# Depthwise-separable convolution of k and v on half blocks, with the raw grids loaded twice

### Which function is being tuned?

```python
qkv = conv1x1(group_norm(x), w_qkv)              # 3 x 8 channels for each of 32 heads
agg = conv5x5_per_channel(qkv, w_dw)             # pad 2
agg = conv1x1_grouped(agg, w_pw, groups=96)      # 8 -> 8 channels in each group
q, k, v = split(concat([qkv, agg]))              # 64 "heads": 32 direct, 32 convolved
q, k = relu(q), relu(k)
kv = einsum('bgnd,bgne->bgde', k, pad_with_ones(v))
out = einsum('bgnd,bgde->bgne', q, kv)
x = x + conv1x1(out[..., :-1] / (out[..., -1:] + 1e-15), w_proj)
# second layer: x = x + conv3x3(quantised group_norm(x), quantised weight) + bias
```

### What does the change do?

The 5 x 5 window of an output block touches four blocks. Output rows and columns that reach into the neighbour block use only some of its positions, so kernel rows for the others are zero. For k and v, partitions now hold 8 positions (half a block in y) of two neighbour grids, shifted by one block in x against each other (2 shifts x 8 positions x 8 channels = 128). The 4 neighbour blocks become 4 products of this kind, and two of them reach only half of the output positions, so they have 64 moving columns in place of 128:

```diff
+    HALVES = ((0, 0, 2, 0, 128), (1, 1, 0, 0, 128), (1, 0, 4, 0, 64), (0, 1, 0, 64, 64))
...
                         for u in range(4):
                             img, s = u // 2, u % 2
-                            for i, (dy, dx) in enumerate(SHIFTS):
-                                x = [view(X[odd][kind], ((2 * (2 * m + img) + part) * 2 + dx) * SHIFTED
-                                          + (8 * s + dy) * BLOCKS, (1, 128)) for part in range(2)]
-                                ins = matmul_pairs(nc, ps(kind, m)[:, u * 128:(u + 1) * 128], x, kernels(kind, dy, dx),
-                                                   i == 0, i == 3)
+                            for i, (which, row, tap, c, n) in enumerate(HALVES):
+                                x = [view(X[odd][kind], ((2 * (2 * m + img) + part) * 2 + which) * SHIFTED
+                                          + (8 * s + row) * BLOCKS, (1, 128)) for part in range(2)]
+                                w = [view(W5[odd][kind], part * (TW // 2) + tap * 4 * D, (1, n)) for part in range(2)]
+                                ins = matmul_pairs(nc, ps(kind, m)[:, u * 128 + c:u * 128 + c + n], x, w, i == 0, i == 3)
```

The raw grids of k and v are each loaded twice as much (two halves, each at two shifts), into one buffer in place of two, so a head's load waits until the head before it is split; q keeps two buffers:

```diff
-        P = [{k: sb(f"P{k}{i}", [128, NB, GRID], f32) for k in KIND} for i in range(2)]
+        P = {k: sb(f"P{k}", [128, 2, NB * GRID], f32) for k in KIND}
...
-                def load_grids(odd, h, kind, again=True):
+                def load_q(odd, h, again=True):
                     if again:
-                        sp.wait_ge(split[kind].sem, split[kind].at(h - 2, 3))
-                    sp.dma_start(P[odd][kind][:], dview(K.grids, (KIND[kind] * HEADS + h) * (D * POS * NB * GRID),
-                                                        (NB * GRID, POS), (POS * NB * GRID, D), (1, NB * GRID)))\
-                        .then_inc(p_in[odd][kind].sem, 16)
+                        sp.wait_ge(split["q"].sem, split["q"].at(h - 2, 3))
+                    sp.dma_start(P["q"][:, odd, :], dview(K.grids, grid_at("q", h), (HEADS * 64 * NB * GRID, 2),
+                                                          (NB * GRID, 64), (1, NB * GRID)))\
+                        .then_inc(q_in[odd].sem, 16)
+
+                def load_halves(kind, h, again=True):
+                    if again:
+                        sp.wait_ge(split[kind].sem, split[kind].at(h - 1, 3))
+                    n = NB * GRID - 1
+                    for which in range(2):
+                        sp.dma_start(P[kind][:, which, 0:n],
+                                     dview(K.grids, grid_at(kind, h) + which * (HEADS * 64 * NB * GRID),
+                                           (1, 2), (NB * GRID, 64), (1, n))).then_inc(p_in[kind].sem, 16)
...
                     if further:
-                        for kind in KIND:
-                            load_grids(odd, h + 2, kind)
-                    store(odd, h)
+                        load_q(odd, h + 2)
+                    if further:
+                        load_halves("v", h + 2)
+                    store(odd, h, 0)
+                    if further:
+                        load_halves("k", h + 2)
+                    store(odd, h, 1)
```

```diff
-                    sp.dma_start(dview(K.grids, place * (128 * POS * NB * GRID) + b * GRID,
-                                       (POS * NB * GRID, 128), (NB * GRID, POS), (1, GRID)),
-                                 view(G[T % 3], 0, (GRID, POS), (1, GRID))).then_inc(g_stored[T % 3].sem, 16)
+                    for pos in positions:
+                        up = (BLK - 1 - pos // BLK) * BLK + pos % BLK
+
+                        sp.dma_start(dview(K.grids, ((place // 2 * 2 + up // 8) * HEADS + place % 2 * 16) * (64 * NB * GRID)
+                                           + up % 8 * (D * NB * GRID) + b * GRID,
+                                           (64 * NB * GRID, 16), (NB * GRID, D), (1, GRID)),
+                                     view(G[T % 3], pos * GRID, (1, GRID))).then_inc(g_stored[T % 3].sem, 16)
...
-                        if i % NCH == NCH - 1:
-                            store_grid(b, i // NCH)
-                    for T in range(3, 6):
+                        if i >= NCH:
+                            store_grid(b, i // NCH - 1, (2 * (i % NCH), 2 * (i % NCH) + 1))
+                    for T in range(2, 6):
                         store_grid(b, T)
```

More of the change, by code:

```diff
@@ L179, in phase_direct @@
         q_relu = signal("q_relu", 16)
-        g_stored = [signal(f"g_stored{i}", 2, 16) for i in range(3)]
+        g_stored = [signal(f"g_stored{i}", 2 * POS, 16) for i in range(3)]
         tk_full, tv_full = signal("tk_full", 2 * NG), signal("tv_full", 2 * NG)
@@ L236, in load_x, with store_grid @@
                         .then_inc(x_in[n].sem, 16)
-                def store_grid(b, T):
-                    wait_grid(sp, b, T * NCH + NCH - 2)
-                    wait_grid(sp, b, T * NCH + NCH - 1)
+                def store_grid(b, T, positions=range(POS)):
+                    if positions[0] == 0:
+                        wait_grid(sp, b, T * NCH + NCH - 2)
+                        wait_grid(sp, b, T * NCH + NCH - 1)
                     place = (T % 2) * 2 + T // 2 if T < 4 else T
-                    sp.dma_start(dview(K.grids, place * (128 * POS * NB * GRID) + b * GRID,
-                                       (POS * NB * GRID, 128), (NB * GRID, POS), (1, GRID)),
-                                 view(G[T % 3], 0, (GRID, POS), (1, GRID))).then_inc(g_stored[T % 3].sem, 16)
+                    for pos in positions:
[4 more added lines that the diff above has]
+                                     view(G[T % 3], pos * GRID, (1, GRID))).then_inc(g_stored[T % 3].sem, 16)
                 def load_xr(b, n):
@@ L301, in _ @@
                 for s in g_stored:
-                    sp.wait_ge(s.sem, s.at(NB - 1, 1))
+                    sp.wait_ge(s.sem, s.at(NB - 1, 2 * POS - 1))
                 for s in pad_stored:
@@ L894, in signal @@
             return signals[-1]
-        P = [{k: sb(f"P{k}{i}", [128, NB, GRID], f32) for k in KIND} for i in range(2)]
-        W5 = [{k: sb(f"W5{k}{i}", [128, 2 * TW], f16) for k in KIND} for i in range(2)]
+        P = {k: sb(f"P{k}", [128, 2, NB * GRID], f32) for k in KIND}
+        W5 = [{k: sb(f"W5{k}{i}", [128, 2 * TW if k == "q" else TW], f16) for k in KIND} for i in range(2)]
         Q16 = [sb(f"Q16{i}", [128, NB, 2, NBLK], f16) for i in range(2)]
@@ L903, in phase_conv @@
         X = [{k: sb(f"X{k}{i}", [128, NB, 2, 2, SHIFTED], f16) for k in KIND} for i in range(2)]
-        p_in = [{k: signal(f"p_in_{k}{i}", 1, 16) for k in KIND} for i in range(2)]
-        w_in = [{k: signal(f"w_in_{k}{i}", BLK, 16) for k in KIND} for i in range(2)]
-        q_stored = [signal(f"q_stored{i}", NB, 16) for i in range(2)]
+        p_in = {k: signal(f"p_in_{k}", 2, 16) for k in "kv"}
+        q_in = [signal(f"q_in{i}", 1, 16) for i in range(2)]
+        PARTS = {"k": 2, "v": 2, "q": 1}
+        w_in = [{k: signal(f"w_in_{k}{i}", PARTS[k], 16) for k in KIND} for i in range(2)]
+        q_stored = [signal(f"q_stored{i}", 2, 16) for i in range(2)]
         zeroed = signal("zeroed", 2)
@@ L925, in rows_of_blocks, with wait_grids @@
         def rows_of_blocks(kind, odd, i, part):
-            half, dx = i // 2, i % 2
-            return view(X[odd][kind], ((half * 4 * 2 + part) * 2 + dx) * SHIFTED,
+            half, which = i // 2, i % 2
+            return view(X[odd][kind], ((half * 4 * 2 + part) * 2 + which) * SHIFTED,
                         (4 * SHIFTED, 4), (BLOCKS, GW), (1, BLOCKS))
         def grid_rows(kind, odd, i):
-            half, dx = i // 2, i % 2
-            return view(P[odd][kind], half * 4 * GRID + dx, (GRID, 4), (GW, GW), (1, BLOCKS))
+            half, which = i // 2, i % 2
+            at = odd * NB * GRID + which if kind == "q" else which * NB * GRID
+            return view(P[kind], at + half * 4 * GRID, (GRID, 4), (GW, GW), (1, BLOCKS))
+        def wait_grids(e, kind, odd, use, h):
+            if kind == "q":
+                e.wait_ge(q_in[odd].sem, q_in[odd].at(use, 0))
+            else:
+                e.wait_ge(p_in[kind].sem, p_in[kind].at(h, 1))
         with nc.Block() as block:
@@ L953, in store @@
[L953 to L959, removed]
+                    at = (KIND[kind] * HEADS + h) * (32 * 2 * EROW)
@@ new lines, in load_kernels @@
+                    if kind == "q":
+                        sp.dma_start(W5[odd]["q"][:], dview(K.kern5, at, (4 * D, BLK), (2 * EROW, 32), (EHALF, 4),
+                                                            (1, TW // 2))).then_inc(w_in[odd]["q"].sem, 16)
+                    else:
+                        for dx in range(2):
+                            sp.dma_start(W5[odd][kind][dx * 64:(dx + 1) * 64, :],
+                                         dview(K.kern5, at + (1 - dx) * EHALF + 2 * 4 * D,
+                                               (4 * D, 2), (2 * EROW, 32), (EROW, 2), (1, TW // 2)))\
```

(64 more changed lines are left out.)

14 lines of the change are left out of this document (5 added, 9 removed).

### What does the profiler show before the change?

The page is one execution under the profiler, slowest core; times in us unless marked ns, Lnnn a source line. Parts: engine busy times, 40 slices in busy tenths (PEclk is TensorE's granted clock), DMA queues, the critical chain, the costliest instruction groups (busy, mean ns, idle before and its releaser), DMA issues. The chain is left out here.

```text
span 3243.1 us, 72706 instructions
## 1 busy us (share of the span) xinstructions
PE 3033.4 (94%) x28192; PEld 2067.9 (64%) x28192; DVE 1947.0 (60%) x3459; ACT 1396.7 (43%) x2097; POOL 1241.3 (38%) x848
## 2 busy tenths in 40 slices
PE   3999999999999996999999999999967999999999
PEld 1566565655666665888888888888853555555454
DVE  7665665656666553454455445445457788777773
ACT  2636455454636344554555554555412222222220
POOL 4133131404123124544544554554454443544430
PEclk9999999999999998999999999999968999999999
DMA  6585756666584558666676676676333333433331
GB/s 200 173 253 142 212 173 189 186 176 196 143 255 123 178 165 193 165 160 146 160 166 145 153 169 147 162 166 145 91 119 111 128 120 112 145 130 130 114 115 72
DMA packets 310029, 504.95 MB, mean 156 GB/s; under 512 B 20528, under 2 KB 203952, under 8 KB 297392
## 3 DMA queue, kind: packets, MB, share of 16 engines
q1 hardware_dynamic: 309680, 500.09, 55.3%
HBM read 277.06 MB, written 222.95 MB: 154 GB/s over the span
## 5 line engine op out<-in xcount | busy, mean ns | idle before, releaser
L1696 PE MATMUL bank<-o_XQ,o_w 128*128 128x512 f16 x2304 | 517.6, 383 | 4.3 <-POOL o_XQ L1346 4.0
L994 POOL TENSOR_TENSOR c_Xv<-c_Pv,c_Xv 128x1088 f16<-128x1088 f32 x128 | 275.5, 2186 | 542.2 <-ACT c_Xv L1012 542.2
L1696 PEld LDWEIGHTS bank<-o_XQ,o_w 128*128 128x128 f16 x2304 | 225.1, 98 | 274.1 <-issue 10.0
L116 PE MATMUL bank<-c_W5k,c_Xk 128*128 128x128 f16 x2048 | 354.0, 220 | 23.0 <-DVE c_Xk L1049 18.0
L116 PE MATMUL bank<-c_W5v,c_Xv 128*128 128x128 f16 x2048 | 352.1, 220 | 4.0 <-issue 4.0
L117 PE MATMUL bank<-c_W5k,c_Xk 128*128 128x128 f16 x2048 | 354.0, 220 | 0.0
L118 PE MATMUL bank<-c_W5k,c_Xk 128*128 128x128 f16 x2048 | 354.0, 220 | 0.0
L117 PE MATMUL bank<-c_W5v,c_Xv 128*128 128x128 f16 x2048 | 352.1, 220 | 0.0
L118 PE MATMUL bank<-c_W5v,c_Xv 128*128 128x128 f16 x2048 | 352.1, 220 | 0.0
L116 PE MATMUL bank<-d_XH,d_wqh 128*128 128x512 f16 x768 | 294.5, 384 | 29.8 <-DVE d_XL L523 12.5
L117 PE MATMUL bank<-d_XH,d_wql 128*128 128x512 f16 x768 | 294.1, 383 | 0.0
(11 more groups left out here) (179 smaller groups left out, 8136.4 us busy)
## 6 DMA issues: line engine op xcount, KB each, us to landing
grids<-d_G SPq DMA_DIRECT2D x48, 2312.0 KB, 12.0
c_Pk<-grids SPq DMA_DIRECT2D x32, 1156.0 KB, 8.5
c_Pv<-grids SPq DMA_DIRECT2D x32, 1156.0 KB, 13.6
c_Pq<-grids SPq DMA_DIRECT2D x32, 1156.0 KB, 17.6
d_X<-xp SPq DMA_DIRECT2D x32, 1024.0 KB, 13.5
d_XR<-xp SPq DMA_DIRECT2D x64, 512.0 KB, 4.3
x1a<-d_XR SPq DMA_DIRECT2D x64, 512.0 KB, 5.8
qconv<-c_Q SPq DMA_DIRECT2D x256, 128.0 KB, 6.5
```

The costliest lines, as they stand in the source:

```text
L116: nc.tensor.matmul(out, wh, mh, start=start, stop=False)
L994: pool.tensor_tensor(rows_of_blocks(kind, odd, i, 1), grid_rows(kind, odd, i), rows_of_blocks(kind, odd, i, 0), ALU.subtract).then_inc(spl ...
L1696: ins = nc.tensor.matmul(ps(("c", i))[:], w1[:, tap * 2 + kt, mt * 128:(mt + 1) * 128], view(XQ[par], kt * PADW * PADW + (8 * n + tap // 3 ...
```

### What were the times without the change?

| | |
|---|---|
| median of 3 runs | 3237.57 us |
| the profiled execution's own time | 3244.9 us |
| its span in the trace | 3243.1 us |
| TensorE busy over the span | 3033.4 us (94%) |
| VectorE, ScalarE, GpSimd busy | 1947.0, 1396.7, 1241.3 us |
| DMA, all queues, over the span | 504.95 MB, 156 GB/s |
| matmuls of the k and v convolution (three lines, k and v) | 12,288 of 28,192 |
| mean granted TensorE clock | 0.976 |

### What did the forecast say?

TensorE was taken to bound the convolution stage: from 34.6 to 30.3 us a head, 32 x 4.3 is 138 us saved, less 8 us at the edges, giving 3108 us, 8 times in 10 between 3070 and 3180 us.

### Did it help?

The edit cost 89.1% of the run time.

| | before | after |
|---|---|---|
| median | 3237.24 us (4 runs, 3236.14 to 3247.27) | 6129.07 us (4 runs, 6126.05 to 6135.92) |
| span of the profiled execution | 3243.1 us | 6128.6 us |

The ratio is 1.8912 (95% interval 1.8882 to 1.8943): the change made the kernel 89% slower. The prediction was 3108 us.

A forecast was written before the change was run, and what follows sets the result against it.

The forecast's parts named there:

- TensorE needs 29.3 us a head: Convolution stage: 64 columns for half of 384 k and v matmuls save 5.3 us a head, leaving 29.3 us.
- About 236 GB/s when full: DMA in the convolution stage: full engines move about 236 GB/s, so a head's 7.5 MB take 31.8 us.
- Strongest way to the other side, 3290 us: Convolution stage: late single-buffer loads behind full DMA engines stall TensorE; 36 us a head, 3290 us; slower at all: 0.07.
- 30.3 us a head: Convolution stage: the time taken for each head, saving 32 x 4.3, or 138 us.
- the discount: Convolution stage DMA: a head needs less than 31.8 us as the small pieces become fewer; no size given.
- follow: Convolution stage: VectorE, ScalarE and GpSimd, busy about half of it, keep up with a faster TensorE.
- 8 us together: Longer start of the convolution stage, 16 stores per grid in the direct stage and output-stage split reads cost 8 us.

### Why was the prediction wrong?

**The main cause.** The changed grid loads have a source whose slowest dimension is 2, and such a transfer goes through 2 of the 16 DMA engines. In the idle time of the convolution stage the DMA share is 0.13 at 54 GB/s. With the same loads re-cut into transfers of 64 rows, same bytes and same buffers, the kernel took 3418.69 us in place of 6129.07. A count of the bytes on those two engines nearly closes: 5 x 1.18 MB of grids at 54 GB/s are 110 us a head, and the k and v kernels (0.26 MB), half of the q kernels (slowest dimension 4, so 0.13 MB if they use four engines) and an eighth of the stores add some 10 us by estimate. That is 119 of the 123.7 us a head. The kernel before, with its grid loads cut into transfers of two positions and no part of the change, rose from 3239 to 4562 us.

The Trainium skill states this rule on its page "DMA: Bandwidth & Descriptors", section "Why a DMA increments its semaphore by 16 and not by 1": the number of engines is the largest one up to 16 that divides the slowest dimension (other than 1) of both sides, and from SyncE it is the lowest-numbered engines that are taken. The traces agree: a share of 0.125 by the rule, 0.13 measured, and many small loads of two positions did not get beyond 0.13 while they were alone. Which two engines they are no trace here shows, only that separate loads share them.

**"TensorE needs 29.3 us a head": the pace was right, the head was not.** Matmuls of 64 columns start every 0.028 us, as was taken from 16-column matmuls, and those of 128 beside them every 0.057. The work of a head is shorter by 5.0 us, which leaves 29.6; the prediction had 5.3 (its own 192 x 0.027 is 5.2). In the changed kernel nothing of it shows, as TensorE waits in some 70% of the stage, and the granted clock falls to 0.50 (the level of 1.2 GHz) in the waits.

**"About 236 GB/s when full": the step that failed.** The prediction let the 7.5 MB of a head move in 31.8 us at this rate. The rate came from a kernel whose grid loads have 16 as slowest dimension, and was applied to transfers without looking at their shape. It was right for those that do spread: with the grid loads in transfers of 64 rows and the kernel loads in transfers of 32 the stage ran at 214 GB/s and a share of 0.92, 233 when full. For the grid loads as the change writes them the rate is 54 GB/s, and a head took 123.7 us. The diff showed it: a leading dimension of 2 in the loads of k, v and q, of 2 and 4 in those of the kernels, where 16 positions or 32 rows had stood.

**"Strongest way to the other side, 3290 us": right in kind, far off in size.** The split does wait for late loads and TensorE for the split, as that sentence had it, but the reason is two engines and not sixteen full ones, and the price is 89 us a head and not 1.4. The kernel with every load spread took 3295.8 us, close to the 3290 of that sentence. That is partly luck: its engines are full, but no split waits for a late load, and 29 us of its time are lost in the direct stage.

**"30.3 us a head": too low even with every load spread over the engines.** It lay below the prediction's own 31.8 us for the DMA, and the discount had no row behind it. With all grid and kernel loads re-cut the kernel took 3295.8 us, 1.8% above before, at 35 us a head. Two things were under-priced. The doubled grids fill the DMA engines: with seven eighths of the second shift left out the ratio to before fell from 1.0178 to 0.9978, 2 us a head. The way from the engines to TensorE is not a late grid, which the prediction feared, as ScalarE waited for none from 1500 to 2200 us. By the packet records it is late instructions: with all of the second shift loaded TensorE has 2.6 us a head of waits without a named releaser, and each of them ends within 1.0 us after a packet of the instruction queue has landed. With most of the shift left out these waits are 0.7 us a head. No run changed the supply of instructions by itself. And the other order of the splits puts VectorE's subtractions beside GpSimd's: they take up to 3.27 us in place of 1.28, and TensorE waits 2.1 us a head for a result behind them (44.9 us in 21 heads, with most of the second shift left out; 30.6 us in 20 heads with all of it). The prediction said that the other engines "follow" because they are half busy. It did not ask which of them would run side by side. That the order of the splits alone brings this wait is read from the traces, as no run changed it by itself. The third part is the clock, which falls to the level of 1.2 GHz for a few us at a time: its mean of 0.95 over the stretch is 1.7 us a head by estimate. With all three taken off 35 us, 29.2 are left, against the 29.6 of the work itself. With most of the second shift left out, 33.3 less 0.7, 2.1 and 1.0 (clock 0.97) is 29.5.

**"8 us together" for the edges: mis-sized.** The direct stage ended 35 us later in the changed kernel, and 29 us later with all convolution loads re-cut (first grid load at 1254.63 us against 1225.68). In two other kernels with the same direct stage it ended some 37 us later. The output stage with its split reads did not change (871 us, before 873). In the direct stage only the grids' stores were changed (16 for each grid in place of one, other addresses, other moments of issue), so the loss must come from them. The traces show how it reaches TensorE. Up to 1220 us VectorE waits 145.5 us for the loads of the image (`d_X` and `d_XR`), before 85.6, and TensorE waits 73.5 us for the two VectorE results behind them, before 42.9. Once issued, a load of `d_X` lands sooner than before, after 7.7 us in place of 13.5. So it seems that the loads are issued later, and the 16 issues for each grid ahead of them in SyncE's order are the likely reason; no run tested it. In the profile of the kernel with all loads re-cut this stage is the larger loss: 29 us, beside 21 us in the convolution stage.

### What carries over to other kernels?

Read the slowest dimension of both sides of every transfer before its bytes: a leading 2 in front of 64 rows is not a tidy way to save an issue, it leaves 2 of 16 DMA engines. In a profile the signs here were a DMA share of 0.13 while everything waited, issues that lasted 20 us in place of 0.6, and loads without a time to landing. A count of bytes per fullest engine is too kind, because issues behind a slow transfer on the same queue wait as well: it was 580 us short for the kernel in which q's load alone had slowest dimension 2. And once the DMA engines are full, ask what else goes through them: here TensorE's own instructions did.

### What did the runs show of the hardware?

- Two DMA engines move 53 to 54 GB/s with pieces of 9.2 KB, 27 GB/s each, while 16 of them full moved 233 GB/s (214 at a share of 0.92), 14.6 each. The full rate has smaller pieces in it too. So 2 of 16 engines cost a factor of 4.3 here, and not of 8.
- Separate transfers with slowest dimension 2 do not spread over other engines: 24 of them a head, in the kernel before, stayed at a share of 0.13 while nothing else was under way.
- Two dimensions that are evenly spaced seem to behave like one: with its slowest dimension written as 2 x 8, a load of 16 positions landed after 8.3 us, before 8.7, and the kernel took 3238.19 us, as before (one run).
- The same subtraction of 128x1088 elements on VectorE takes 1.28 us alone and up to 3.27 us beside GpSimd's, which itself goes from 2.19 to 2.69 us on average. The Trainium skill, "Advanced Engine Details and Errata", section "Mode Summary", says that VectorE's second SBUF port is shared with GpSimd, so that GpSimd's instructions and those of VectorE in its two-port modes interfere with or block each other. The traces agree that the two engines slow each other; that this subtraction, which has two inputs from SBUF, counts as such an instruction is not shown here.
- With full DMA engines TensorE seems to wait for its own instructions. With the engines 0.92 busy it had 52 us in 700 of waits without a named releaser (up to 8.4 us each), with a share of 0.70 it was 15 us, and in the kernel before 5. All 31 such waits from 1300 to 2350 us of the first of these kernels end 0.3 to 1.0 us after a 16,384 B packet of the instruction queue; these packets come 9 us apart.
